# An RWKV block and a mixture of experts on one core: the first pass's last sequence and what follows it, written out in an order of their own

### What is the reference?

```python
xk, xv, xr = (x * mix + shifted(x) * (1 - mix) for mix in (mix_k, mix_v, mix_r))
k, v, r = xk @ Wk.T, xv @ Wv.T, xr @ Wr.T
def step(carry, kv):                      # along the tokens of a sequence
    a, b = carry
    out = (a + exp(u + kt) * vt) / (b + exp(u + kt))
    return (a * ew + exp(kt) * vt, b * ew + exp(kt)), out
attn = (sigmoid(r) * wkv) @ Wo.T
x1 = x + layernorm(attn(layernorm(x)))
xf = layernorm(x1)
scores = softmax(xf @ gate_w.T + gate_b)  # 8 experts, the top 2 taken
y = sum over the 2 experts of gate * (silu(xf @ w1.T + b1) * (xf @ w3.T + b3)) @ w2.T + b2
z = (silu(xf @ ws1.T + bs1) * (xf @ ws3.T + bs3)) @ ws2.T + bs2     # the shared expert, 512 wide
out = x1 + layernorm(y + z)
```

### What does the change do?

Sequences 13, 14 and 15 are called THIRD, SECOND and LAST. The steps end with body 14, and each engine then runs a finish() in which body 15 and the drain are one written-out order. In it the turned xf of SECOND and LAST go to k_ps and r_ps, their logits and counts to v_ps, the inner products alternate between h1_ps/h3_ps and the two banks of turn_ps, and the outer products of SECOND and LAST use shared_ps and k_ps. High and low halves of h of LAST go to the rooms of z and g. VectorE makes the low halves of h of SECOND and LAST, the reciprocals of LAST's second half are done in two parts, and the tile tables are made in three parts between the products. A clear covers 256 rows instead of 512, and the one of the spare region comes earlier. The diff, cut to its core:

```diff
+        THIRD, SECOND, LAST = SEQS - 3, SEQS - 2, SEQS - 1
+        f_ps = (k_ps, r_ps)
+        late_y_ps = [bank[:, :].rearrange("p (j n) -> p j n", n=C) for bank in (shared_ps, k_ps)]
+        late_logits_ps = v_ps[:, 0:SUBS * 2 * E].rearrange("p (j e) -> p j e", e=2 * E)
+        late_before_ps = v_ps[:, 0:(SUBS + 1) * E].rearrange("p (j e) -> p j e", e=E)
+        def late_h_ps(q):
+            return (turn_ps[:, 0, :], turn_ps[:, 1, :]) if q % 2 else (h1_ps[:, :], h3_ps[:, :])
+        def late_h(s, q):
+            if s == LAST:
+                return z_hi[:, q, :] if q < CC else g_hi[:, q - CC, :]
+            return h_hi[:, q, :]
+        def late_h_low(s, q):
+            if s == LAST:
+                return z_lo[:, q, :] if q < CC else g_lo[:, q - CC, :]
+            return h_lo[:, q, :]
 
         def words(ap):
...
-                sp.dma_start(by_tiles(slots_x[bass.ds(at, TILE), :]), nobody[:, :, :].to_broadcast([P, SUBS, ROW]))\
-                    .then_inc(cleared, 16)
+                sp.dma_start(by_tiles(slots_x[bass.ds(at, SLOT_TILE), :]),
+                             nobody[:, :, :].to_broadcast([P, SLOT_TILE // P, ROW])).then_inc(cleared, 16)
...
+            steps(sp, body, -1, *LOOP, SEQS)
+            sp.wait_ge(nobody_ready, 3)
+            clear(E * REGION)
+            store_y(THIRD, 0)
+            store_x1(LAST, 1)
+            store_y(THIRD, 1)
+            clear_tails()
+            for s in (SECOND, LAST):
+                for half in range(2):
+                    store_y(s, half)
...
+            def late_turn_xf(s):
+                pe.wait_ge(xf_ready, s + 1)
+                pe.wait_ge(exps_ready, 6 * SEQS)
+                if s == LAST:
+                    pe.wait_ge(flo_ready, 2 * s)
+                for c in range(CC):
+                    for j in range(SUBS):
+                        last = pe.transpose(f_ps[c][:, j * P:(j + 1) * P], xf[s % 2][:, j, c * P:(c + 1) * P], eye[:, :])
+                    last.then_inc(f_turned, 1)
+            def late_route(s):
+                pe.wait_ge(flo_ready, 2 * s + 2)
+                pe.wait_ge(v_used, 2 * SEQS)
+                if s == LAST:
+                    pe.wait_ge(counts_read, s)
+                p = s % 2
+                for j in range(SUBS):
+                    for n, (a, c, cols) in enumerate(((f_hi, 0, 2 * E), (f_lo, 0, E), (f_lo, 1, E), (f_hi, 1, 2 * E))):
+                        last = pe.matmul(late_logits_ps[:, j, 0:cols], a[p][:, c, j * P:(j + 1) * P], gw_both[:, c, 0:cols],
+                                         start=(n == 0), stop=(n == 3))
+                last.then_inc(logits_done, 1)
+            def late_count(s):
+                pe.wait_ge(mask_ready, s + 1)
+                for back in range(SUBS + 1):
+                    last = pe.matmul(late_before_ps, (ones_s if back else tri_s)[:, :],
+                                     mask[:, SUBS - back:2 * SUBS + 1 - back, :], start=(back == 0), stop=(back == SUBS))
+                last.then_inc(counted, 1)
+            def late_inner(s, q):
+                at = s * Q + q
+                pe.wait_ge(flo_ready, 2 * s + 2)
+                if s == SECOND and q == 1:
+                    pe.wait_ge(on_ready, SEQS)
+                for which, out, read in ((0, late_h_ps(q)[0], silu_ready), (1, late_h_ps(q)[1], h_ready)):
+                    pe.wait_ge(read, at if (s, q) == (SECOND, 0) else at - 1)
+                    n = 0
+                    for c in range(CC):
+                        for a, b in ((w13["hi"], f_hi), (w13["hi"], f_lo), (w13["lo"], f_hi)):
+                            last = pe.matmul(out, a[:, which, c, q * P:(q + 1) * P], b[s % 2][:, c, :],
+                                             start=(n == 0), stop=(n == 5))
+                            n += 1
+                last.then_inc(inner_done, 1)
+            def late_outer(s, half):
+                if s == THIRD:
+                    pe.wait_ge(hlo_ready, (s + 1) * Q)
+                    pe.wait_ge(y_read, 2 * s + half)
+                    out = y_ps
+                else:
+                    pe.wait_ge(late_hlo_ready, (s + 1 - SECOND) * Q)
+                    if s == LAST or half == 0:
+                        pe.wait_ge(y_read, 2 * s if s == SECOND else 2 * s - 1 + half)
+                    out = late_y_ps[half]
+                for j in range(SUBS // 2):
+                    n = 0
+                    at = (half * (SUBS // 2) + j) * P
+                    for q in range(Q):
+                        hi, lo = late_h(s, q), late_h_low(s, q)
+                        for a, b in ((hi, w2["hi"]), (lo, w2["hi"]), (hi, w2["lo"])):
+                            last = pe.matmul(out[:, j, :], a[:, at:at + P], b[:, q, :],
+                                             start=(n == 0), stop=(n == 3 * Q - 1))
+                            n += 1
+                last.then_inc(y_done, 1)
+            def finish():
+                kvr(LAST, 0, (HERE,))
+                turn_xf(THIRD, 1, 0)
+                kvr(LAST, 0, (REST, SHIFT))
+                turn_xf(THIRD, 1, 1)
+                project(SECOND)
+                route(THIRD, 1)
+                kvr(LAST, 1, (HERE, REST, SHIFT))
+                count_tokens(THIRD)
+                inner(THIRD, 1, 0)
+                outer(THIRD - 1, 0)
+                inner(THIRD, 1, 1)
+                outer(THIRD - 1, 1)
+                inner(THIRD, 1, 2)
+                inner(THIRD, 1, 3)
+                late_turn_xf(SECOND)
+                project(LAST)
+                late_route(SECOND)
+                late_outer(THIRD, 0)
+                late_count(SECOND)
+                late_inner(SECOND, 0)
+                late_outer(THIRD, 1)
+                late_inner(SECOND, 1)
+                late_turn_xf(LAST)
+                late_inner(SECOND, 2)
+                late_route(LAST)
+                late_inner(SECOND, 3)
+                late_count(LAST)
+                late_inner(LAST, 0)
+                late_outer(SECOND, 0)
+                late_inner(LAST, 1)
+                late_inner(LAST, 2)
+                late_inner(LAST, 3)
+                late_outer(SECOND, 1)
+                late_outer(LAST, 0)
+                late_outer(LAST, 1)
...
+            steps(pe, body, 0, *LOOP, LAST)
+            finish()
...
+            def late_f_high(s):
+                for c in range(CC):
+                    act.wait_ge(f_turned, 2 * s + c + 1)
+                    act.wait_ge(inner_done, (s - 1) * Q)
+                    act.wait_ge(logits_done, s - 1)
+                    act.activation(f_hi[s % 2][:, c, :], f_ps[c][:, :], ACT.Copy).then_inc(fhi_ready, 1)
+            def late_silu(s, q):
+                act.wait_ge(inner_done, s * Q + q + 1)
+                act.wait_ge(h_ready, s * Q + q - 1)
+                act.activation(act_h[q % 2][:, :], late_h_ps(q)[0], ACT.Silu, bias=bias[:, 0, q:q + 1])\
+                    .then_inc(silu_ready, 1)
+            def late_h_high(s, q):
+                act.wait_ge(h_ready, s * Q + q + 1)
+                if s == LAST:
+                    act.wait_ge(kvr_done, 2 * SEQS)
+                    act.wait_ge(o_done, SEQS)
+                else:
+                    act.wait_ge(y_done, 2 * s)
+                act.activation(late_h(s, q), h[q][:, :], ACT.Copy).then_inc(hhi_ready, 1)
+            def late_read_y(s, half):
+                act.wait_ge(y_done, 2 * s + half + 1)
+                act.wait_ge(y_stored[half], 16 * s)
+                act.activation(y[half][:, :, :], late_y_ps[half], ACT.Copy).then_inc(y_read, 1)
+            def finish():
+                h_high(THIRD - 1, 3)
+                f_high(THIRD, 1, 0)
+                exps(LAST, 0)
+                f_high(THIRD, 1, 1)
+                high_w(LAST)
+                gate_exp(THIRD)
+                exps(LAST, 1)
+                prepare(2 * LAST, ACT.Silu)
+                normalise_o(SECOND, 0)
+                silu(THIRD, 0)
+                read_y(THIRD - 1, 0)
+                silu(THIRD, 1)
+                g_high(LAST, 0)
+                read_y(THIRD - 1, 1)
+                h_high(THIRD, 0)
+                h_high(THIRD, 1)
+                silu(THIRD, 2)
+                normalise_x1(SECOND, 0)
+                h_high(THIRD, 2)
+                g_high(LAST, 1)
+                late_f_high(SECOND)
+                silu(THIRD, 3)
+                prepare(2 * LAST + 1, ACT.Exp)
+                h_high(THIRD, 3)
+                gate_exp(SECOND)
+                normalise_o(LAST, 1)
+                prepare(2 * LAST + 2, ACT.Silu)
+                read_y(THIRD, 0)
+                late_silu(SECOND, 0)
+                read_y(THIRD, 1)
+                normalise_x1(LAST, 1)
+                late_h_high(SECOND, 0)
+                late_silu(SECOND, 1)
+                late_f_high(LAST)
+                late_h_high(SECOND, 1)
+                late_silu(SECOND, 2)
+                prepare(2 * LAST + 3, ACT.Exp)
```

(175 more changed lines are left out.)

21 lines of the change are left out of this document (5 added, 16 removed).

### What does the profiler show before the change?

The page is one execution under the profiler, slowest core; times in us unless marked ns, Lnnn a source line. Parts: engine busy times, 40 slices in busy tenths (PEclk is TensorE's granted clock), DMA queues, the critical chain, the costliest instruction groups (busy, mean ns, idle before and its releaser), DMA issues. The chain is left out here.

```text
span 1165.3 us, 23279 instructions
## 1 busy us (share of the span) xinstructions
PE 998.3 (86%) x6344; PEld 883.9 (76%) x6344; DVE 884.2 (76%) x2213; ACT 568.1 (49%) x1027; POOL 772.7 (66%) x790
## 2 busy tenths in 40 slices
PE   4658999999999999999995775969999999999452
PEld 3546878887888788878785665969999999998331
DVE  6688888998899889988986233757776777776486
ACT  4355556655665566556543432424443444444265
POOL 2355787779777877787677531457766767666498
PEclk9779999999999999999998877989999999999655
DMA  5331444344434442344232137588778878887697
GB/s 187 89 99 49 142 149 125 101 135 142 132 96 133 140 144 89 128 140 153 73 119 74 69 130 253 123 221 166 114 117 205 164 165 197 169 203 149 193 399 299
DMA packets 109813, 174.06 MB, mean 149 GB/s; under 512 B 13741, under 2 KB 77896, under 8 KB 109512
## 3 DMA queue, kind: packets, MB, share of 16 engines
q1 hardware_dynamic: 78136, 121.02, 32.5%
q0 software_dynamic: 26592, 35.67, 17.6%
q10 hardware_dynamic: 5040, 16.85, 3.8%
HBM read 173.53 MB, written 78.21 MB: 216 GB/s over the span
## 5 line engine op out<-in xcount | busy, mean ns | idle before, releaser
L1521 POOL DMA_INDIRECT sum_y<-e_y,e_row_at x142 | 223.5, 1574 | 43.9 <-issue 41.1
L1353 PE MATMUL e_h_ps<-e_z_hi,e_w 128*128 128x256 f32 x1136 | 218.1, 285 | 18.9 <-DVE e_h L1436 10.8
L1353 PEld LDWEIGHTS e_h_ps<-e_z_hi,e_w 128*128 128x128 f32 x1136 | 182.1, 192 | 22.2 <-DVE e_h L1436 11.1
L1165 POOL DMA_INDIRECT slots_x<-f_xf,f_at x128 | 138.1, 1079 | 35.5 <-issue 35.5
L1353 PE MATMUL e_h_ps<-e_z_lo,e_w 128*128 128x256 f32 x568 | 160.5, 283 | 0.0
L1397 ACT ACTIVATE e_act_h<-e_h_ps,e_w 128x256 f32<-128x256 f32 x142 | 67.3, 475 | 187.6 <-PE e_h_ps L1353 162.6
L1369 PE MATMUL e_y_ps<-e_w,e_h_hi 128*128 128x256 f32 x568 | 118.4, 292 | 1.1 <-DVE e_h_lo L1443 1.1
L574 PE MATMUL f_h_ps<-f_f_hi,f_w_hi 128*128 128x512 f32 x256 | 108.4, 423 | 6.7 <-ACT f_h_room L720 3.9
L1436 DVE SCALAR_TENSOR_TENSOR e_h<-e_h_ps,e_w,e_act_h 128x256 f32<-128x256 f32 x142 | 68.1, 483 | 60.7 <-ACT e_act_h L1397 58.5
L852 DVE RECIPROCAL f_den<-f_den 128x256 f32<-128x256 f32 (+1 forms) x48 | 109.2, 2279 | 0.6
L1353 PEld LDWEIGHTS e_h_ps<-e_z_lo,e_w 128*128 128x128 f32 x568 | 108.3, 191 | 0.0
(11 more groups left out here) (221 smaller groups left out, 2993.8 us busy)
## 6 DMA issues: line engine op xcount, KB each, us to landing
e_w<-w_split SPq DMA_DIRECT2D x71, 514.0 KB
e_w<-w_split SPq DMA_DIRECT2D x71, 512.0 KB
e_w<-w_split ACTq DMA_DIRECT2D x71, 512.0 KB
e_x_in<-slots_x SPq DMA_DIRECT2D x71, 260.0 KB
f_x_in<-x SPq DMA_DIRECT2D x16, 512.0 KB, 5.3
f_x_res<-x SPq DMA_DIRECT2D x16, 512.0 KB, 4.7
x_dram<-f_x_room SPq DMA_DIRECT2D x16, 512.0 KB, 2.9
sum_y<-f_y SPq DMA_DIRECT2D x32, 256.0 KB, 2.2
```

Of the source, the lines that this page charges most:

```text
L1165: pool.indirect_dma_start(out=slots_x[:, :], out_offset=bass.IndirectOffsetOnAxis(ap=at[p][:, j, k:k + 1], axis=0), in_=xf[p][:, j, :], in ...
L1353: last = pe.matmul(h_ps[q][:, which, :], w13(p, q, part)[:, which, c, :], z[p % 2][:, c, :], start=(n == 0), stop=(n == 5))
L1521: pool.indirect_dma_start(out=dst[:, :], out_offset=bass.IndirectOffsetOnAxis(ap=row_at[p][:, j:j + 1], axis=0), in_=y[p][:, j, :], in_off ...
```

### How long did it take before?

| what | us |
| --- | --- |
| median of 3 runs | 1165.63 (1164.04 to 1171.86) |
| the profiled execution's own time | 1167.16 |
| its span in the profile | 1165.3 |
| TensorE matmuls busy | 998.3 (86%) |
| VectorE busy | 884.2 (76%) |
| GpSimd busy | 772.7 (66%) |
| ScalarE busy | 568.1 (49%) |

### What was expected?

Waits, not an engine, bound the first pass's end: from 620 us, 45 to 49 work, about 5 projection, 8 waits and clock, 7 y and start; load near 687, 25 us earlier. Predicted 1141 us, 8 in 10 between 1131 and 1152.

### What happened to the run time?

Run time went down by 2.4%.

The changed kernel takes 1136.64 us (median of 4, 1133.64 to 1142.68) where the kernel before takes 1164.91 us: a ratio of 0.9763, 95% interval 0.9733 to 0.9793. Measured again with another set of runs of the kernel before (1167.19 us there), it took 1140.01 us, ratio 0.9764 (0.9730 to 0.9798). So the change takes off 27 to 28 us, 2.4%.

A forecast was written before the change was run, and what follows sets the result against it.

The forecast's parts named there:

- That end is bound by a chain of waits, not by an engine.: End of the first pass: waits on f_lo, the mask and in-order queues bound it; TensorE busy 63.6 of 100 us.
- Transposes of xf waiting for f_lo of the one shared bank (11.1 us): End of the first pass: first link named in the chain of waits, 11.1 us, with xf given its own bank.
- The sum: From 620 us, work, projection delay, waits and y handling put the second pass's first load near 687 instead of 712 us.
- 45 to 49 us of TensorE work: End of the first pass, from 620 us: TensorE's work at full clock, 45 to 49 us.
- About 5 us until the last projection: End of the first pass: about 5 us until the last gate's projection can run.
- About 8 us of waits and lost clock: End of the first pass: about 8 us of waits and lost clock beside TensorE's work.
- About 7 us for reading and storing y and starting the pass: Between the first pass's work and the second pass's first load: some 7 us to read and store y and start.
- 25 us earlier: Second pass's first load near 687 us in place of 712, 25 us earlier; 1165.6 - 25 is 1141 us.
- The 12 us data wait stays mostly: Start of the second pass: its first transposes' 12.0 us wait for data mostly remains.
- The clears: SyncE, issued 687.4 to 703.6 us: on the path to the second pass; rows of each halved, no separate gain given.
- The other side (clock starved at 0.50, 1192 us): A wait in the new queues starves TensorE: 49 us become nearly 98, load at 738 us; chance of slower 0.03.

### Why was the prediction right, and where its steps were off?

**The main cause.** The kernel gained because the end of the first pass, where no coming sequence fills TensorE's waits, was written out anew on all engines; free PSUM banks alone give little. In the old order the last sequence stands behind the one before it at many places of the in-order queues. With all the new rooms but the old order the kernel took 1164.28 us, 0.3% less than before (ratio 0.9970, 0.9954 to 0.9986); with the rooms and the rest of the change it took 1136.64 and 1140.01 us, 2.4% less. In the drain, from the transposes of the second last sequence's xf to the last outer product, the same 323 matmuls take 64.6 us instead of 87.2: 14.6 us fewer waits and 8.0 us less busy time at a granted clock of 0.92 instead of 0.80. The new order without the new banks was not tried, so whether it needs them is open; only the second pair of banks for the inner products was taken out of it, and the second pass began no later (1.7 us sooner, at a higher granted clock).

**No single place carries it.** The second pass's first load comes 24.5 us earlier, and the rooms alone bring 3.6 of them. Moving the last norm ahead of the silu in the old order made the norm 6.6 us sooner, the xf behind it 1.3 us and the second pass's start 2.1; in the new order, putting that norm back moved it by 2.8 us and the start by 0.1. Putting VectorE's old order of the last full body back made the gate 4.5 us later and the start 2.3. Putting the low halves back on GpSimd cost 1.9 us, the old clears and tables 4.6. These undone one by one come to 8.9 of the 24.5 us. The rest, TensorE's order of the whole drain among it (outer products of the third last sequence ahead of the count, where the old order waits 4.0 us for the mask), was not tried piece by piece. That the banks alone are not the cause is shown; how the gain divides among the orders of the queues beyond these pieces is not.

**"That end is bound by a chain of waits, not by an engine."** Right. TensorE's waits in the drain fell from 24.9 to 10.3 us with the arithmetic the same, and the granted clock rose from 0.80 to 0.92.

**"Transposes of xf waiting for f_lo of the one shared bank (11.1 us)", the first wait named.** Misread in its weight. The forecast gave no size to the banks alone, but put them first. With the banks free and the old order, the longest of these waits (6.9 us, before the second group of transposes) was replaced by one of 6.1 us for the low half of the last gate, which came 48.3 us after the last transpose of a normed x either way. The trace's releaser is the last thing waited for, and not what comes when it is gone. The Trainium skill, PSUM — Partial Sum Buffer, section "PSUM bank collisions raise a hardware error", says that PSUM accesses of different engines should be guarded by semaphores per bank. This wait is such a guard (and needed for the data too: each group of transposes fills the bank's 512 columns), and another bank does away with it. No run here shows a collision; the runs show that the wait goes with another bank, and that all the new rooms together bought 3.6 us at the second pass's start.

**The sum.** It counted the terms from the start of the drain to the second pass's first load. 45 to 49 us of TensorE work was 54.3 us busy at a mean clock of 0.92, by estimate 50.0 at full clock: just over. About 5 us until the last projection was 1.6. About 8 us of waits and lost clock was 8.7 + 4.3 = 13.0, the term most off. About 7 us for reading and storing y and starting the pass was 4.0. Together 68.6 us where 65 to 69 were forecast. That it came so close is luck in part: three terms missed by 3 to 5 us, and the errors cancel. The first load was forecast near 687 us and came at 691.0 and 688.5 us in two profiles, whose drains began at 622.4 and 619.9 us.

**"25 us earlier".** The first load is 24.5 us earlier against the same point of the program. The time fell by 27 to 28 us, 1141 forecast and 1136.64 measured. The difference is in the second pass, which the change leaves alone: 378.8 us from its first load to the last stage's before, 372.6 and 377.4 us in two profiles of the changed kernel, 376.8 to 381.2 us in the seven other kernels. So most of that extra is scatter; that earlier or smaller clears give a microsecond or two of it isn't excluded.

**"The 12 us data wait stays mostly."** Right: the second pass's first transposes waited 12.0 us for their rows before and 10.4 after.

**The clears.** The forecast counted them as on the path, without a size. In the kernel before they went beside the last outer products and cost little: 5.9 us from the last outer product to the first load against 4.1 after. In the new order they would cost: with nine clears of 512 rows behind the second last sequence's stores and the tables in one piece at the end, the last y waited from 680.3 to 687.8 us for its store. The split tables are no gain in themselves: in that same kernel the outer products ended 5.8 us sooner, of which the tables can account for at most 3.9 (1.9 us were there before their place). Early small clears together with tables at the end were not tried.

**The other side (clock starved at 0.50, 1192 us)** did not happen; the longest wait left in the drain is 3.8 us. The clock did fall before: it was 0.50 (1.2 GHz) from 625 to 630 us, when TensorE had stood idle for 6.9 us up to 626.5 us; in the changed kernel it was 1.00 (2.4 GHz) in that stretch. The changed kernel's clock fell too, later and for less: 0.66 from 645 to 655 us, around the 3.8 us wait that ended at 647.9 us. The Trainium skill, TensorE: Matmul & The Clock Gate, Part 1, says that the gate halves TensorE's clock when the engine has been little used. The trace agrees. Taken over the whole drain, 14.6 us fewer waits came with 8.0 us less busy time.

### What carries over to other kernels?

In a software pipeline, look at the drain apart from the loop: here the last item had no successor to hide behind, and in in-order queues it paid at several places for standing behind its predecessor. Write the drain out from the last item's chain, on all engines at once, and judge by a full variant of "rooms without order": moving one place handed most of the wait to the next queue (6.6 us at the norm were 2.1 at the end). Compare stages from a common point of the program: two profiles of the changed kernel differed by 0.1 us there, where whole times scatter by several. Look at the granted clock even so, because between kernels it moved such a stage by over 1 us.

### What did the runs show of the hardware?

- The stage times repeat much better than the whole. In two profiles of the changed kernel the second pass's first load came 109.8 and 109.7 us after the last transpose of a normed x, while over all kernels the program's start to that point took 577.3 to 581.2 us and the unchanged second pass 372.6 to 381.2 us. One place of that second pass, some 50 us after its first load: TensorE stood still for 9.4 us in the kernel before and 4.5 in the changed one, behind VectorE, which had waited for scatters to sum_y.

```profile
DVE e_first_too L1468 <- DMA sum_y<-e_y,e_row_at: 12.8, 2, 8.4
...
PE e_h_ps L1353 <- DVE e_h L1436: 9.4, 2, 7.2
```

```profile
DVE e_first_too L1820 <- DMA sum_y<-e_y,e_row_at: 9.3, 2, 4.9
...
PE e_h_ps L1705 <- DVE e_h L1788: 4.5, 2, 2.3
```

These are waits of the kernel before (757 to 777 us) and the changed one (736 to 756 us). They are part of the scatter: the changed kernel's second profile, with 377.4 us for the second pass, lost 3.6 us there in the same way and 3.6 more to loads of expert weights.

- Most of the time that the clears held SyncE's queue was not the issue of the stores. In the kernel before the nine clears of 520 KB stretch over 16.2 us: 2.8 us of that is one wait for VectorE's table of free slots, and each of the eight clears behind it takes 1.6 us, in which it loads its slot number into the queue's registers, works out the address and issues the store. Here are the load and the issue (least, median and most ns), in the kernel before and in the changed one:

```profile
L394 SPq TENSOR_LOAD <-f_free_slot x8: 283/728/914, 690.7 to 701.9; - x8
L385 SPq DMA_DIRECT2D slots_x<-f_x_in x9: 372/379/469, 687.4 to 703.2; - x9
```

```profile
L409 SPq TENSOR_LOAD <-f_free_slot x8: 273/332/538, 662.6 to 672.1; - x8
L402 SPq DMA_DIRECT2D slots_x<-f_x_in x9: 367/384/802, 638.2 to 673.0; - x9
```

The issue takes 0.38 us in the median with both sizes of clear, about as long as a lone store of y (0.37 us); only the first store of y behind the old clears took 1.36 us. The load went from 0.28 us at the second of the eight to 0.91 at the last, while the clears were under way; with the clears of 260 KB its median was 0.33 us. Why the load gets longer is not shown. What stands behind the clears in that queue waits for all of this, not only for its own data.
